# Slot tiles of a routed expert layer worked in the order in which they fill

**Profile.** How to read it: one execution, slowest core, us unless ns; L and a number is a source line. 1 busy time by engine, 2 the same in 40 slices (tenths; PEclk the granted TensorE clock), 3 DMA queues, 4 the chain that set the end, 5 groups by cost and what they waited for, 6 DMA issues and landing times.

```text
span 4351.8 us, 52573 instructions
## 1 busy us (share of the span) xinstructions
PE 2832.8 (65%) x14024; PEld 2066.0 (47%) x14024; DVE 2046.7 (47%) x5316; ACT 879.7 (20%) x2295; POOL 1342.8 (31%) x1435
## 2 busy tenths in 40 slices
PE   0152005888886298693775989999979536936364
PEld 0122002444444197573774744466757336925253
DVE  7981005777775233406676432344465641243323
ACT  0001002233332032203441033410031012311121
POOL 0577776777761422000000100000101453221432
PEclk9997557999996599895787999999999758967588
DMA  0431003444453265470014600077717325641156
GB/s 14 45 59 33 2 2 101 159 157 159 158 153 66 100 206 191 167 239 4 20 43 160 210 3 0 0 237 220 241 43 255 117 78 175 206 154 41 55 167 200
DMA packets 287488, 504.80 MB, mean 116 GB/s; under 512 B 64046, under 2 KB 161110, under 8 KB 287286
## 3 DMA queue, kind: packets, MB, share of 16 engines
q1 hardware_dynamic: 235590, 398.37, 29.3%
q0 software_dynamic: 51696, 103.76, 8.3%
HBM read 401.03 MB, written 100.96 MB: 115 GB/s over the span
## 4 chain that ended last, share of the span: by engine, by line
PE 59%; POOL 12%; DVE 10%; issue 8%; DMA 5%; ACT 2%; POOLq 1%; SPq 1%; ACTq 1%; DVEq 1%
PE psum L873 17%; PE psum L1173 10%; POOL edge_slots L562 8%; PE psum L692 7%; PE psum L701 6%; PE psum L2318 5%; PE psum L2329 5%; PE psum L1986 3%; POOL rows_by_slot L2205 3%; DMA arena<-rows_by_slot 3%; PE psum L1163 2%; DVE big_b L420 1%; POOLq L214 1%; PE psum L2306 1%; PE psum L961 1%
## 5 line engine op out<-in xcount | busy, mean ns | idle before, releaser
L873 PE MATMUL psum<-big_a_rounded,arena_rounded 128*128 128x512 f32 (+1 forms) x3125 | 764.9, 401 | 93.4 <-DMA arena_rounded<-adjacency 93.4
L873 PEld LDWEIGHTS psum<-big_a_rounded,arena_rounded 128*128 128x128 f32 (+1 forms) x3125 | 576.4, 188 | 241.8 <-issue 98.4
L692 PE MATMUL psum<-big_b 128*128 128x512 f16 x1320 | 370.1, 390 | 324.4 <-DVE big_b L668 323.4
L651 POOL DMA_INDIRECT big_b<-table,edge_row x440 | 452.8, 1029 | 183.5 <-PE psum L701 103.7
L1173 PE MATMUL psum<-w_area,arena 128*128 128x256 f32 (+2 forms) x1400 | 428.4, 443 | 18.6 <-ACT arena L1239 8.6
L562 POOL DMA_INDIRECT edge_slots<-arena x391 | 383.4, 981 | 136.0 <-issue 108.1
L666 DVE TENSOR_SCALAR big_b<-big_b,last_in_chunk 128x1600 f16<-128x1600 f16 x440 | 300.2, 682 | 160.0 <-PE psum L701 125.4
L1173 PEld LDWEIGHTS psum<-w_area,arena 128*128 128x128 f32 x1400 | 285.4, 237 | 137.1 <-issue 98.4
L692 PEld LDWEIGHTS psum<-big_b 128*128 128x128 f16 x1320 | 132.5, 100 | 448.3 <-issue 337.4
L911 POOL TENSOR_TENSOR big_b<-big_b,w_area 128x256 f32<-128x256 f32 (+1 forms) x75 | 56.9, 794 | 870.8 <-ACT w_area L902 870.8
L701 PE MATMUL psum<-big_b 128*128 128x256 f32 x880 | 311.3, 437 | 0.0
(11 more groups left out here) (387 smaller groups left out, 4123.3 us busy)
## 6 DMA issues: line engine op xcount, KB each, us to landing
arena_rounded<-adjacency SPq DMA_DIRECT2D x250, 384.0 KB, 3.8
big_b<-in_L_ffn_W_dram SPq DMA_DIRECT2D x112, 512.0 KB, 3.3
arena_rounded<-adjacency SPq DMA_DIRECT2D x125, 448.0 KB, 4.3
arena_rounded<-adjacency SPq DMA_DIRECT2D x125, 352.0 KB, 3.6
arena<-rows_by_slot SPq DMA_DIRECT2D x168, 129.0 KB, 3.2
adjacency<-big_b SPq DMA_DIRECT2D x25, 800.0 KB
adjacency<-big_b SPq DMA_DIRECT2D x25, 768.0 KB, 3.9
big_a<-outputs_by_token SPq DMA_DIRECT2D x24, 640.0 KB, 9.2
```

The lines of the kernel that those rows point to most:

```text
L651: pool.indirect_dma_start(self.rows[:, k % STEP, :], None, c.table, bass.IndirectOffsetOnAxis(ap=c.edge_row[:, k:k + 1], axis=0)).then_inc ...
L692: pe.matmul(region[:, 512 * j:512 * (j + 1)], self.of_src[:, k, :], self.of_dst[:, k, 512 * j:512 * (j + 1)], start=False, stop=False, ski ...
L873: ins = pe.matmul(out, left, self.parts[:, s, :], start=s == 0, stop=last, skip_group_check=True)
```

**Old kernel.**

| what | us |
|---|---|
| median of 3 executions (lowest, highest) | 4351.27 (4346.43, 4353.14) |
| the profiled execution: own time; its span | 4353.85; 4351.8 |
| PE, DVE, POOL, ACT busy | 2832.8, 2046.7, 1342.8, 879.7 |
| L2205 scatters of rows, 150 in three stages: busy | 145.4 |
| L2318 and L2329, products of the experts: PE busy | 285.1 and 272.7 |
| one scatter of rows from issue to landing, median in the first stage | 2.5 |
| one load of slot rows (L2285) from issue to landing, median | 3.0 |
| L1698 and L1700, comparisons at the end of the routing: mean of one | 0.63 and 0.62 |
| L1449, adding the own row before the fourth layer's routing: 15 on VectorE | 4.9 |
| L2397, weighing one slot tile on VectorE: mean | 0.48 |

**Reference program.**

```python
def routed(tokens, router, W1, b1, W2, b2):        # tokens [3125, 256], H = 512, 512, 256
    top_w, top_e = top_2_of(tokens @ router)       # weights by softmax
    y = 0
    for e in range(8):
        h = act(tokens @ W1[e] + b1[e])            # gelu, relu, gelu
        y = y + (h @ W2[e] + b2[e]) * weight_of(e, top_w, top_e)
    return tokens + y
```

**Patch.** The two records of a token (first and second choice) lie in separate tiles, the second copied by ScalarE during `Route`, so no record is rewritten between scatters. `ScatterRows` issues the two scatters of the first eight token tiles and ends without waiting; the other 17 token tiles are scattered inside `RoutedExperts`, two before each of the first 17 result scatters. A new stage `OrderTiles` gives each slot tile a key (how many token tiles must be in before it is full, empty ones last) and sorts the tiles by it, with small VectorE operations and two small matmuls. SyncE reads the place of the next slot tile from that order and waits for the group of token tiles that the j-th tile can need at most. `BiasStart` goes in the three routed stages: a copy of b2 is picked by ScalarE for each slot tile and added by VectorE ahead of the weighing. The own row of the fourth layer is added after `OrderTiles` instead of ahead of `Route`. Left out of the diff: the places of the buffers and the counters of `OrderTiles`.

```diff
@@ -1690,18 +1689,15 @@
             step(dve.tensor_reduce(slot[:, k, :], self.eq, AX_X, ALU.add))
         rest = slot[:, :, TILES - 1]
-        step(dve.tensor_scalar(rest, rest, self.trash, self.real, ALU.subtract, ALU.mult))
-        step(dve.tensor_scalar(rest, rest, self.trash, None, ALU.add))
-        step(dve.tensor_copy(d.slots, self.slot))
-        shape = [P, SLOT_TILES, EXPERTS]
-        for edge, counted in ((self.start, self.begun), (self.end, self.over)):
-            step(dve.tensor_tensor(self.compared, self.slot_number.unsqueeze(2).broadcast_to(shape),
-                                   edge.unsqueeze(1).broadcast_to(shape), ALU.is_ge))
-            step(dve.tensor_reduce(counted, self.compared, AX_X, ALU.add))
-        step(dve.tensor_tensor(d.valid, self.begun, self.over, ALU.subtract))
-        step(dve.tensor_scalar(d.expert, self.begun, -1.0, None, ALU.add))
-        step(dve.tensor_copy(d.records[:, :, D], self.w1))
-        step(dve.tensor_copy(d.second_gate, self.w2))
+        step(dve.tensor_tensor(rest, rest, self.trash, ALU.subtract))
+        step(dve.tensor_scalar(rest, rest, self.real, None, ALU.mult))
+        step(dve.tensor_tensor(rest, rest, self.trash, ALU.add))
+        v = c.v
+        v.mark(dve.tensor_copy(d.slots, self.slot))
+        v.mark(dve.tensor_copy(d.first[:, :, D], self.w1))
+        for rows, lo, hi in d.rest_of_second:
+            v.mark(dve.tensor_copy(rows[:, :, D], self.w2[:, lo:hi]))
+        v.wait(dve)
     def tensor(self, pe):
         c = self.c
...
@@ -1717,10 +1713,22 @@
         pe.matmul(c.bank[1][:, 0:EXPERTS], c.ones[0:LAST, :], self.logits[0:LAST, TILES - 1, :],
                   start=True, stop=True).then_inc(self.pool_sum.sem, 1)
+    def copy_rows(self, act, lo, hi):
+        d = self.dispatch
+        for rows, first, last in d.rest_of_second:
+            low, high = max(lo, first), min(hi, last)
+            if low < high:
+                act.copy(rows[:, low - first:high - first, 0:D], d.first[:, low:high, 0:D])
     def scalar(self, act):
+        if self.dispatch is not None:
+            self.copy_rows(act, 0, 12)
         for n, what in enumerate(self.exps):
             act.wait_ge(self.asked.sem, self.q0 + n + 1)
             act.activation(what, what, ACT.Exp).then_inc(self.answered.sem, 1)
+        if self.dispatch is not None:
+            self.copy_rows(act, 12, TILES)
     def vector(self, dve):
         c, v, T = self.c, self.c.v, self.T
...
@@ -1806,6 +1814,7 @@
             step(dve.tensor_tensor(self.w2, self.e2, self.w1, ALU.mult))
         if self.dispatch is not None:
             self.place(dve, step)
+            return
         step(dve.tensor_tensor(self.first, self.first, over(self.w1, EXPERTS), ALU.mult))
         step(dve.tensor_tensor(self.second, self.second, over(self.w2, EXPERTS), ALU.mult))
         if T == 1:
...
@@ -2190,44 +2222,105 @@
     def __init__(self, c, dispatch):
         self.c, self.d = c, dispatch
-        self.halves = [(0, 13), (13, TILES)]
-        self.scattered = [[c.counter(f"rows_scattered{2 * k + h}", 0) for h in range(2)] for k in range(2)]
-        self.s0 = [[self.scattered[k][h].reserve(16 * (hi - lo)) for h, (lo, hi) in enumerate(self.halves)]
-                   for k in range(2)]
-        self.changed = c.counter("records_changed")
-        self.n0 = self.changed.reserve(4)
+        self.groups = [(0, 4), (4, 6), (6, 8), (8, 11), (11, 15), (15, 20), (20, TILES)]
+        self.begun = 8
+        self.scattered = [c.counter(f"rows_scattered{g}", 0) for g in range(len(self.groups))]
+        self.s0 = [s.reserve(32 * (hi - lo)) for s, (lo, hi) in zip(self.scattered, self.groups)]
+    def scatter(self, pool, t):
+        d = self.d
+        g = [lo <= t < hi for lo, hi in self.groups].index(True)
+        for k in range(2):
+            pool.indirect_dma_start(
+                self.c.by_slot, bass.IndirectOffsetOnAxis(ap=d.slots[:, k * TILES + t:k * TILES + t + 1], axis=0),
+                d.record(k, t), None).then_inc(self.scattered[g].sem, 16)
+    def wait_for(self, eng, g):
+        lo, hi = self.groups[g]
+        eng.wait_ge(self.scattered[g].sem, self.s0[g] + 32 * (hi - lo))
     def gpsimd(self, pool):
-        c, d = self.c, self.d
-        def scatter(k, h):
-            for t in range(*self.halves[h]):
-                pool.indirect_dma_start(
-                    c.by_slot, bass.IndirectOffsetOnAxis(ap=d.slots[:, k * TILES + t:k * TILES + t + 1], axis=0),
-                    d.records[:, t, :], None).then_inc(self.scattered[k][h].sem, 16)
-        def landed(k, h):
-            lo, hi = self.halves[h]
-            pool.wait_ge(self.scattered[k][h].sem, self.s0[k][h] + 16 * (hi - lo))
-        scatter(0, 0)
-        scatter(0, 1)
-        for h, (lo, hi) in enumerate(self.halves):
-            landed(0, h)
-            pool.tensor_copy(d.records[:, lo:hi, D], d.second_gate[:, lo:hi]).then_inc(self.changed.sem, 1)
-            pool.tensor_copy(d.records_i[:, lo:hi, D + 1], d.second_id[:, lo:hi]).then_inc(self.changed.sem, 1)
-            pool.wait_ge(self.changed.sem, self.n0 + 2 * h + 2)
-            scatter(1, h)
-        for h in range(2):
-            landed(1, h)
+        for t in range(self.begun):
+            self.scatter(pool, t)
+class OrderTiles(Stage):
+    def __init__(self, c, route):
+        self.c, self.r, self.d = c, route, route.dispatch
+        n = [route.used]
+        def part(size):
+            n[0] += size
+            return c.arena[:, n[0] - size:n[0]]
+        self.grown, self.less = part(TILES * EXPERTS), part(TILES * EXPERTS)
+        self.bound, self.missing, self.begun, self.key, self.at = (part(1) for _ in range(5))
+        self.started = part(EXPERTS)
+        self.diagonal, self.smaller = part(SLOT_TILES), part(SLOT_TILES)
+        self.moved = part(2 * SLOT_TILES)
+        assert n[0] <= 6500
+        self.asked = c.counter("tile_keys_ready")
+        self.q0 = self.asked.reserve(2)
+        self.answered = c.counter("tile_keys_spread")
+        self.a0 = self.answered.reserve(2)
+    def vector(self, dve):
+        c, r, d, v = self.c, self.r, self.d, self.c.v
+        T = SLOT_TILES
+        def step(ins):
+            v.mark(ins)
+            v.wait(dve)
+        step(dve.tensor_tensor(self.grown, r.so_far, r.total, ALU.add))
+        step(dve.tensor_scalar(self.bound, c.partition, float(P), float(P), ALU.mult, ALU.add))
+        step(dve.tensor_scalar(self.less, self.grown, self.bound, None, ALU.is_lt))
+        step(dve.tensor_reduce(self.missing, self.less, AX_X, ALU.add))
+        step(dve.tensor_scalar(self.started, r.start, self.bound, None, ALU.is_lt))
+        step(dve.tensor_reduce(self.begun, self.started, AX_X, ALU.add))
+        step(dve.scalar_tensor_tensor(out=self.key, in0=self.begun, scalar=-float(TILES), in1=self.missing,
+                                      op0=ALU.mult, op1=ALU.add))
+        step(dve.scalar_tensor_tensor(out=self.key, in0=self.key, scalar=64.0, in1=c.partition,
+                                      op0=ALU.mult, op1=ALU.add))
+        dve.tensor_scalar(self.diagonal[0:T, :], c.ident[0:T, 0:T], self.key[0:T, :], None, ALU.mult
+                          ).then_inc(self.asked.sem, 1)
+        dve.wait_ge(self.answered.sem, self.a0 + 1)
+        step(dve.tensor_scalar(self.smaller, c.bank[2][:, 0:T], self.key, None, ALU.is_lt))
+        step(dve.tensor_reduce(self.at, self.smaller, AX_X, ALU.add))
+        v.mark(dve.tensor_scalar(self.moved[0:T, 0:T], c.iota[0:T, 0:T], self.at[0:T, :], c.partition[0:T, :],
+                                 ALU.is_equal, ALU.mult))
+        v.wait(dve)
+        dve.tensor_scalar(self.moved[0:T, T:2 * T], c.iota[0:T, 0:T], self.at[0:T, :], self.begun[0:T, :],
+                          ALU.is_equal, ALU.mult).then_inc(self.asked.sem, 1)
+        dve.wait_ge(self.answered.sem, self.a0 + 2)
+        order, begun = c.bank[3][:, 0:T], c.bank[3][:, T:2 * T]
+        v.mark(dve.tensor_copy(d.order, order))
+        v.mark(dve.tensor_scalar(d.expert, begun, -1.0, None, ALU.add))
+        v.mark(dve.tensor_scalar(d.slot_number, order, float(P), c.partition, ALU.mult, ALU.add))
+        v.mark(dve.tensor_copy(d.begun, begun))
+        v.wait(dve)
+    def tensor(self, pe):
+        c, T = self.c, SLOT_TILES
+        pe.wait_ge(self.asked.sem, self.q0 + 1)
+        pe.matmul(c.bank[2][:, 0:T], c.ones[0:T, :], self.diagonal[0:T, :], start=True, stop=True
+                  ).then_inc(self.answered.sem, 1)
+        pe.wait_ge(self.asked.sem, self.q0 + 2)
+        pe.matmul(c.bank[3][:, 0:2 * T], c.ones[0:T, :], self.moved[0:T, :], start=True, stop=True
+                  ).then_inc(self.answered.sem, 1)
 class RoutedExperts(Stage):
-    def __init__(self, c, dispatch, W1, b1, w2, H, func, affine):
+    def __init__(self, c, dispatch, scatter, W1, b1, w2, b2, H, func, affine):
         self.c, self.d, self.W1, self.w2, self.H, self.func = c, dispatch, W1, w2, H, func
```

(107 more changed lines are left out.)

**Predicted.** In each routed stage GpSimd's row scatters, then TensorE, were taken to bound. Savings of 50 and 50 us in the first two stages and 39 in the last, about 140 us, gave 4210 us, range 4180 to 4250.

**Effect.** Faster: a run takes 2.7% less time than it did.

The changed kernel takes 4233.56 us (median of 4, 4228.03 to 4238.01) against 4351.88 us (median of 4): ratio 0.973, 95% interval 0.9713 to 0.9747, so 118 us less. The forecast was 4210 us, with a range from 4180 to 4250. The profiled execution has a span of 4226.2 us and took 4228.03 us, the shortest of the four; it is 125.6 us shorter in span than the one of before.

The account below looks back on a forecast made before the run.

Parts of the forecast that it names:

- The first product of a stage: Each routed stage: first scatter to first expert product takes some 22 us instead of 77.6, so 55 us go.
- The ordering of the tiles: Each routed stage: sorting the slot tiles should hide behind the scatters ahead of the first product, adding no time.
- The routing: Before the scatters: ends about 3 us sooner as its comparisons move; last stage 5 us more, own row added later.
- The slower tiles: Slot tiles in the experts: 8 us given back in each of the first two stages, 14 plus 10 in the last.
- the further register read on SyncE: Ahead of each row load: one more register read, within the allowance of 8, 8 and 10 us shared with DMA crowding.
- the crowded DMA engines: Scatters share DMA engines with the weight loads: within the same allowance of 8, 8 and 10 us in the three stages.
- The bias: Adding b2 for each slot tile costs VectorE about 0.5 us a tile, for which it has room.
- The way to be slower: SyncE's longer chain and crowded DMA engines stretch all 168 tiles by over 1.2 us each, near 4390 us; slower: chance 0.04.

**Why the forecast held as a sum, and where its terms missed.**

**The main cause is the overlap.** The forecast was 4210 us (4180 to 4250), 140 less than before; measured were 4233.6, which is 118 less. The changed kernel is faster because TensorE starts on slot tiles while GpSimd still scatters rows. With all scatters put ahead of the experts again, and all else of the change kept, the kernel took 4352.9 us, the same as before (ratio 1.0003, interval 0.999 to 1.0015), so the overlap is worth 119 us there. That it is just the time of before is a coincidence: without the overlap the rest of the change saves 34 us, and the register read in it costs 35.5. The steps, each measured:

- The kernel before took 4351.4 us.
- The change without the overlap, and with SyncE reading the place of a slot tile ahead of time, took 4317.4, 34 us less. The trace shows 17.5 us less from the start of the routing to the first scatter, and 17.3 less from there to the first product, now that no record is rewritten between scatters and no drain (what an engine runs when it leaves a stage) is waited out ahead of the first load.
- With the overlap it took 4204.0, another 113 us less.
- With the place read between the two loads, where the change reads it, it took 4233.6, 30 us more.

That the slot tiles have to be sorted for this is argued from the kernel, not shown: no run overlapped the two with the tiles left in slot order.

**The first product of a stage: right.** The forecast counted twelve scatters at 1.28 us, a landing, a row load and 1 us of SyncE, 22 us instead of 77.6. Measured were 23.1, 22.4 and 21.9 us in the three stages, 163.7 us less in all, where 165 were forecast. In part this is luck, as two terms missed in opposite ways: in the first stage the twelfth scatter landed after 5.33 us, not 2.5, and the row load took 2.31, not 3.5. The ordering of the tiles does hide: its last VectorE operation ended at 1428.8 us in the first stage, and the first eight token tiles were being scattered until 1443.6.

**The routing: right in direction, too small.** Three us a stage were forecast, from the comparisons that move away. Measured were 5.8 to 5.9 us. In the first stage the comparisons and what follows from them took 3.1 us at the end of the routing; the three operations that had made the gates for the removed bias product, 0.37 us each and at the very end, went as well, and had not been counted. Some 1.5 us more went in small steps.

**The slower tiles: the sum nearly right, the term mis-sized and its parts wrong.** The forecast gave back 8, 8 and 24 us; the trace shows 12.3, 15.4 and 19.9, 47.6 in all against 40. It put 14 us of the last stage down to GpSimd issuing three indirect DMAs in 3.84 us a tile. GpSimd does run back to back there, 3.8 us a tile, as its timeline in the kernel after shows:

```profile
4033.67 0.96 POOL L2527 DMA_INDIRECT outputs_by_token<-arena,edge_row  x1 [0.30 <-issue]
4034.94 0.96 POOL L2234 DMA_INDIRECT rows_by_slot<-big_a,edge_row  x1 [0.31 <-issue]
4036.20 0.96 POOL L2234 DMA_INDIRECT rows_by_slot<-big_a,edge_row  x1 [0.30 <-issue]
4037.47 0.96 POOL L2527 DMA_INDIRECT outputs_by_token<-arena,edge_row  x1 [0.30 <-issue]
```

But the first 18 tiles of that stage went at 3.35 us each, faster than GpSimd; the four output buffers held the lag. What TensorE waited for there were rows (total, times, longest; 60 us of the kernel before, from 4152 us on, and of the kernel after, from 4010 on):

```profile
PE psum L2306 <- DMA arena<-rows_by_slot: 10.2, 13, 1.9
...
PE psum L2411 <- DMA arena<-rows_by_slot: 20.1, 18, 2.0
```

The forecast did name the further register read on SyncE, but gave it and the crowded DMA engines 26 us together. Reading the place ahead, and nothing else, made the kernel 29.6 us faster; in one profile of each kernel the tiles were 3.7, 7.6 and 13.2 us faster in the three stages. What then remained, 8.6, 7.8 and 6.7 us, lay in the first 18 tiles, beside the scatters, and went with them: with both away the stages took 564.9 us from first to last weighing, and 564.7 before the change.

GpSimd's pace was hidden in the change, not absent. With the place read ahead the rows of the last stage came sooner, GpSimd fell further behind, and four times from its 14th tile on VectorE stood still with no product missing. A result's scatter, the addition that needs its buffer again four tiles later, and all such waits of VectorE from 4010 to 4062 us in that kernel:

```profile
4040.16 0.96 POOL L2534 DMA_INDIRECT outputs_by_token<-arena,edge_row  x1 [0.30 <-issue]
...
4044.19 0.42 DVE L2523 TENSOR_TENSOR arena<-psum,arena 128x256 f32<-128x256 f32 x1 [2.52 <-issue]
...
DVE arena L2523 <- issue: 6.4, 4, 2.5
```

The profile does not name what ended these waits; in the kernel's order of work the landing of that scatter is what is left. On this reading part of what the scatters cost in the last stage is GpSimd's pace, as the forecast had it.

That the row loads are late beside the scatters because they share the DMA engines is read from their landing time, a median of 3.9 us beside the scatters, 3.1 after them, and 3.0 for the first tiles of the kernel with all scatters put ahead; no run varied the traffic alone. The Trainium skill, page "DMA: Bandwidth & Descriptors", section "SWDGE vs HWDGE vs iDMA", says that the DMAs that GpSimd builds and those of the hardware queues feed different queues inside the same engines, which serve them in turn; the longer landing, 3.9 against 3.1 us, agrees.

**The end of a stage: not seen.** The load of the results came 3.1 to 3.2 us later after the last weighing in each stage, 9.5 us in all, most of it GpSimd's drain, 7.40 us instead of 4.62. With the scatters out of the experts' stage it was 4.63 again.

**The bias: right.** VectorE had room for it. With b2 left out the kernel took 4232.0 us, no different from the 4233.6 with it.

**The way to be slower** was a longer chain on SyncE and crowded DMA engines. The first is shown, the second argued, and together with GpSimd's pace they cost 48 us over 168 tiles, 0.28 us each, not the 1.2 us that would have eaten the gain.

Together: 17.5 and 163.7 us less, 47.6, 9.5 and 0.3 more, and about 5 us less where the own row of the fourth layer left the path, make 129 us less, where the two profiled spans differ by 125.6. The rest, some 3 us the other way, lies outside the routed stages: from the load of the first stage's results to the routing of the second pass 1801.6 us, against 1795.9 before. Its cause stays open. The medians differ by 118 and not 126 us mostly because the profiled execution of the changed kernel was its shortest. That the time fell into the range is in part luck too: the routing gave 8.5 us more than forecast, and the end of the stages took 9.5 that the forecast did not have.

**What to carry to other kernels.**

When a phase bound by one engine's issue rate stands ahead of a phase bound by another, sorting the work by when its input is complete can let the second begin after a fraction of the first, and the most that can be won is read from the trace as the idle time of the second engine. Then look at every instruction that the new order puts between a wait and a load: a register read of 0.73 us on the queue that feeds 168 tiles cost 30 us, though that queue waited for part of every tile, and moving it behind the load gave them back. The queue's free time was of no use, since it is spent ahead of the weight load, which waits until the product three tiles back has freed its buffer; what stands between that wait and the row load delays the rows. An engine that serves more slowly than its consumer works costs nothing as long as the buffers between them hold the lag; when the consumer was made faster, by the place read ahead, four buffers no longer seem to have been enough from the 14th tile of the last stage on.

**What the runs showed of the hardware.**

- A drain that GpSimd began after the last of its indirect DMAs took a time by the number of those issued since the drain before: 2.08 us for 25, 4.14 for 50, 4.62 for 56, 7.40 for 90, 0.082 to 0.083 us each. That does not hold everywhere: the drain behind the 391 scatters of the edge sort took 6.61 us, and those behind the 16 scatters that a stage of the changed kernel starts with ended 2.4 to 3.4 us after GpSimd was done with the last of them. At the end of a stage the drain stands on the path.
- One indirect DMA of 128 rows keeps GpSimd for 0.97 us and the next starts 1.27 to 1.28 us after it, beside busy TensorE, VectorE and hardware queues as well as alone; its landing comes later (2.5 us in the median alone, 4.4 beside the slot tiles of the first stage). By the Trainium skill, page "Perfetto Trace Analysis", section "DMA Instruction — SWDGE (GPSIMD)", such a row in a profile ends when the descriptors are made, not when the data has moved; the 0.97 and 2.5 us of this trace agree.
- A register read from on-chip memory on SyncE, with what goes with it, put 0.73 us between two DMA issues (1.17 against 0.44 us).
